# Causal attention in a decoder: two narrow query blocks of a head pair in one pair of score banks

## The edit

The scores of blocks 0 and 1 of a head pair, 128 and 256 keys wide, now lie side by side in one pair of banks. Both groups of products are issued together, VectorE waits for both and takes both maxima one behind the other, and ScalarE waits for both maxima. The other items keep a pair of banks each. `PLACE` gives an item's pair of banks and its first column, and `HELD_BY` how many items back the one lies whose exponentials have to be done before the pair is written again.

```diff
--- before.py
+++ after.py
@@ -1156,6 +1156,10 @@
 BLOCKS = (0, 1, 2, 3)
 
 
+PLACE = ((0, 0), (0, 2 * P), (1, 0), (0, 0), (1, 0), (1, 2 * P), (0, 0), (1, 0))
+HELD_BY = (2, 3, 3, 2, 2, 3, 3, 2)
+
+
 def stage_attention1(nc, g):
 
     with ExitStack() as ctx:
@@ -1206,6 +1210,13 @@
         def has_unit(i): return i < N
         def has_next(i): return i + 1 < N
         def has_last(i): return i >= 1
+        def heads(it):
+
+            k, first = PLACE[it]
+            return score[k][:, :, first:first + (BLOCKS[it % SB] + 1) * P]
+
+        def shared(it): return it + 2 if it % SB == 0 else it + 1
+
         def by_act(j, sb): return (j, sb) in ((0, 3),)
 
         def unit_of(i, it):
@@ -1292,16 +1303,16 @@
                 t, sb, p = ITEMS * i + it, BLOCKS[it % SB], it // SB
                 width = (sb + 1) * P
 
-                wait(pe, ex, 2 * (t - 1) + 4 * ITEMS * r)
+                wait(pe, ex, 2 * (t - HELD_BY[it] + 1) + 4 * ITEMS * r)
                 if it % SB == 0:
 
                     pe.wait_ge(pje, 3 * i + 2 + p + 6 * r)
                 for j in range(2):
                     h = slice(HD1 * j, HD1 * j + HD1)
-                    pe.matmul(score[t % 2][:, j, 0:width], q_s[i % 2][p][h, sb * P:(sb + 1) * P],
+                    pe.matmul(heads(it)[:, j, :], q_s[i % 2][p][h, sb * P:(sb + 1) * P],
                               k_s[i % 2][h, 0:width], start=True, stop=False)
                 for j in range(2):
-                    last = pe.matmul(score[t % 2][:, j, sb * P:width], g.ident16[:, :], causal[:, :],
+                    last = pe.matmul(heads(it)[:, j, sb * P:width], g.ident16[:, :], causal[:, :],
                                      start=False, stop=True)
                 last.then_inc(s_s, 1)
 
@@ -1346,8 +1357,10 @@
 
             def body(i, r):
                 for it in range(ITEMS):
-                    if has_unit(i):
+                    if has_unit(i) and it % SB != 1:
                         scores_of(i, r, it)
+                        if it % SB == 0:
+                            scores_of(i, r, it + 1)
                     back, it2 = unit_of(i, it - LAG)
                     if has_unit(back) and back >= 0:
                         turn_of(back, r, it2)
@@ -1395,11 +1408,11 @@
 
             def exp_of(i, r, it):
                 t, width = ITEMS * i + it, (BLOCKS[it % SB] + 1) * P
-                act.wait_ge(mx, t + 1 + 2 * ITEMS * r)
+                act.wait_ge(mx, ITEMS * i + shared(it) + 2 * ITEMS * r)
 
                 wait(act, tps, 2 * (t - RING + 1) + 4 * ITEMS * r)
                 for j in range(2):
-                    act.activation(prob[t % RING][:, j, 0:width], score[t % 2][:, j, 0:width], ACT.Exp,
+                    act.activation(prob[t % RING][:, j, 0:width], heads(it)[:, j, :], ACT.Exp,
                                    bias=nmax[:, t % RING, j:j + 1], accum_out=rsum[:, t % RING, j:j + 1]).then_inc(ex, 1)
 
             def copy_turn(i, r, it, j):
@@ -1444,8 +1457,8 @@
 
             def max_of(i, r, it):
                 t, width = ITEMS * i + it, (BLOCKS[it % SB] + 1) * P
-                dve.wait_ge(s_s, t + 1 + 2 * ITEMS * r)
-                dve.tensor_reduce(nmax[:, t % RING, :], score[t % 2][:, :, 0:width], AX_X, ALU.max,
+                dve.wait_ge(s_s, ITEMS * i + shared(it) + 2 * ITEMS * r)
+                dve.tensor_reduce(nmax[:, t % RING, :], heads(it), AX_X, ALU.max,
                                   negate=True).then_inc(mx, 1)
 
             def invert(i, r, it):
@@ -1463,8 +1476,10 @@
 
             def body(i, r):
                 for it in range(ITEMS):
-                    if has_unit(i):
+                    if has_unit(i) and it % SB != 1:
                         max_of(i, r, it)
+                        if it % SB == 0:
+                            max_of(i, r, it + 1)
                     back, it2 = unit_of(i, it - 1)
                     if has_unit(back) and back >= 0:
                         invert(back, r, it2)
```

## The computation

```python
x = x + _L0_attn_ref(_layernorm(x), ...)     # and the rest of layer 0
...
def _L1_attn_ref(x, Wq, Wk, Wv, Wo):
    HQ, HKV, HD = (16, 4, 64)
    G = HQ // HKV
    q = (x @ Wq).reshape(b, t, HKV, G, HD)
    k = (x @ Wk).reshape(b, t, HKV, HD)
    v = (x @ Wv).reshape(b, t, HKV, HD)
    scores = jnp.einsum('bqhgd,bkhd->bhgqk', q, k) / jnp.sqrt(jnp.float32(HD))
    causal = jnp.tril(jnp.ones((t, t), bool))
    scores = jnp.where(causal, scores, NEG)
    attn = jax.nn.softmax(scores, axis=-1)
    ctx = jnp.einsum('bhgqk,bkhd->bqhgd', attn, v).reshape(b, t, HQ * HD)
    return ctx @ Wo
...
x = x + _L1_attn_ref(_layernorm(x), L1_attn_Wq, L1_attn_Wk, L1_attn_Wv, L1_attn_Wo)
```

## Where the time went without the edit

| | |
|---|---|
| median of 3 runs | 1078.62 us (1075.86 to 1081.54) |
| the profiled execution | 1079.66 us, span 1077.8 us |
| TensorE busy (PE) | 950.1 us, 88% of the span |
| VectorE busy (DVE) | 789.2 us, 73% |
| ScalarE busy (ACT) | 626.8 us, 58% |
| GpSimd busy (POOL) | 468.2 us, 43% |
| granted clock of TensorE, mean | 0.917 |

### Profiler output for the unedited kernel

One profiled execution on the slowest core, in us unless ns is written; L12 is line 12 of the kernel. 1 busy time (PEld: TensorE's weight loads), 2 busy tenths in 40 slices (PEclk: granted clock), 3 DMA queues, 4 the chain that ended last, 5 costly groups with the idle time before them and its releaser, 6 DMA issues. The chain is left out here.

```text
span 1077.8 us, 21395 instructions
## 1 busy us (share of the span) xinstructions
PE 950.1 (88%) x6161; PEld 491.4 (46%) x6161; DVE 789.2 (73%) x1676; ACT 626.8 (58%) x1546; POOL 468.2 (43%) x715
## 2 busy tenths in 40 slices
PE   3679999999999997789969999999999997887197
PEld 2212233333323334456644555655565554566197
DVE  7788999999999986566646656665665665787554
ACT  3628888888888884312246556656656652333154
POOL 4221554454455462310025445545444553765544
PEclk9558999999999998699989999999999998787599
DMA  3000000000000000267260000000000000000240
GB/s 86 4 14 22 1 2 2 1 0 0 0 0 0 0 1 2 93 246 300 88 195 16 9 9 16 7 7 7 15 7 7 9 1 1 0 2 5 84 125 21
DMA packets 31773, 37.82 MB, mean 35 GB/s; under 512 B 11945, under 2 KB 28629, under 8 KB 30560
## 3 DMA queue, kind: packets, MB, share of 16 engines
q1 hardware_dynamic: 28672, 15.52, 5.4%
q0 software_dynamic: 3040, 21.55, 5.1%
HBM read 16.06 MB, written 21.45 MB: 35 GB/s over the span
## 5 line engine op out<-in xcount | busy, mean ns | idle before, releaser
L656 DVE TENSOR_REDUCE a_nmax<-a_rows 128x2 f32<-128x1024 f32 x256 | 299.2, 1218 | 14.6 <-PE a_rows L498 11.4
L795 ACT ACTIVATE a_probs<-a_turned 128x512 f32<-128x512 f32 x512 | 269.8, 604 | 44.0 <-PE a_turned L520 42.4
L1265 POOL TENSOR_TENSOR a_prob<-a_prob,a_rinv 128x256 f32<-128x256 f32 (+3 forms) x128 | 159.7, 1253 | 173.2 <-DVE a_rinv L1455 172.9
L1448 DVE TENSOR_REDUCE a_nmax<-a_score 128x2 f32<-128x256 f32 (+3 forms) x128 | 105.6, 825 | 124.9 <-PE a_score L1304 120.9
L1402 ACT ACTIVATE a_prob<-a_score,a_nmax 128x128 f32<-128x128 f32 (+3 forms) x256 | 132.5, 523 | 82.6 <-DVE a_nmax L1448 81.4
L520 PE MATMUL a_turned<-a_q,a_qk 32*128 32x512 bf16 x512 | 137.2, 391 | 6.0 <-ACT a_probs L795 4.4
L483 PE MATMUL a_acc<-a_probs,a_vg 128*32 128x512 f32 x1024 | 139.0, 615 | 0.8 <-ACT a_probs L795 0.7
L498 PE MATMUL a_rows<-a_qk 32*128 32x512 bf16 x512 | 111.9, 401 | 13.1 <-DVE a_nmax L656 5.9
L1301 PE MATMUL a_score<-a_k_s,a_q_s 64*128 64x384 f32 (+3 forms) x512 | 103.7, 481 | 2.2 <-ACT a_prob L1402 1.3
L520 PEld LDWEIGHTS a_turned<-a_q,a_qk 32*128 32x128 bf16 x512 | 35.2, 91 | 153.0 <-ACT a_probs L795 129.3
L1461 DVE COPY a_pt<-a_turn 128x128 f32<-128x128 f32 (+3 forms) x224 | 92.3, 448 | 1.4 <-PE a_turn L1315 1.4
(11 more groups left out here) (327 smaller groups left out, 1599.3 us busy)
## 6 DMA issues: line engine op xcount, KB each, us to landing
xs_sorted<-m_blank POOLq DMA_DIRECT2D x9, 1935.0 KB, 6.8
m_m_w<-L_ffn_w SPq DMA_DIRECT2D x8, 512.0 KB, 7.9
c_xs<-xs_sorted SPq DMA_DIRECT2D x23, 129.0 KB, 2.1
a_wq<-L_attn_Wq SPq DMA_DIRECT2D x16, 128.0 KB, 2.1
g_X<-x SPq DMA_DIRECT2D x4, 256.0 KB, 4.9
g_m_wgu<-L_ffn_gate_up_proj SPq DMA_DIRECT2D x8, 128.0 KB, 2.3
a_wk<-L_attn_Wk SPq DMA_DIRECT2D x32, 32.0 KB, 1.9
g_m_wdn<-L_ffn_down_proj SPq DMA_DIRECT2D x8, 64.0 KB, 2.7
```

Of the source, the lines that this page charges most:

```text
L656: dve.tensor_reduce(nmax[i % 2][:, p // 2, (p % 2) * 2:(p % 2) * 2 + 2], rows[n % 2][:, :, :], AX_X, ALU.max, negate=True).then_inc(row_ou ...
L795: act.activation(probs[:, (tb % 2) * 4 + j, :], turned[n % 3][:, :], ACT.Exp, scale=float(HD0) ** -0.5).then_inc(turn_out, 1)
L1265: pool.tensor_tensor(pr, pr, spread(rinv[:, t % RING, :], 2, width), ALU.mult).then_inc(scl, 1)
L1448: dve.tensor_reduce(nmax[:, t % RING, :], score[t % 2][:, :, 0:width], AX_X, ALU.max, negate=True).then_inc(mx, 1)
```

## Expected

TensorE, full in the second attention, was taken as the limit; late copies would idle it some 1.1 us at each of 31 narrow pairs, 34 us more, giving 1113 us, 8 times in 10 between 1097 and 1123.

## Measured

Run time went up by 3.9%.

| | before | after |
|---|---|---|
| median, 4 runs of each | 1079.71 us (1075.86 to 1081.54) | 1120.88 us (1117.51 to 1122.51) |
| ratio after to before, estimated over the runs | | 1.0389, 95% interval 1.036 to 1.0418 |
| span of the profiled execution | 1077.8 us | 1120.8 us |
| TensorE busy in the whole span | 950.1 us | 950.8 us |

The change makes the kernel 41.2 us slower. No engine got more work: TensorE is busy for the same 950 us, in a span that is 43 us longer. In the new program the lines of this attention have moved: L1312 is the score products, L1315 the causal mask, L1326 the transposes, L1461 the maxima, L1468 the reciprocals, L1474 VectorE's copies.

A forecast was written before the change was run, and what follows sets the result against it.

The forecast's parts named there:

- TensorE sets the time and has nothing to gain: Second attention: TensorE is busy 40.00 of 40 us, so an earlier score group gains it nothing.
- The other side that the prediction named: TensorE's full row hides waits; one hand-over fewer per pair saves 0.17 us 32 times, 1073 us; faster by over 0.5%: 0.05.
- VectorE's order holds the copy back: Narrow pairs: VectorE takes two maxima before reciprocal and copies, so the first copy is done 1.80 us after the causal product starts.
- only one group of transposes left to do meanwhile: TensorE at a narrow pair: transposes start 0.13 us after the causal product and last 0.61, so it is free at 0.74.
- The sum: Per narrow pair: copy done at 1.80 us, TensorE free at 0.74, still for 1.06, with hand-over 1.1; 31 times, 34 us.
- the hand-over: From VectorE's copy to TensorE's next transposes: raises the standstill per pair from 1.06 to some 1.1 us.
- the maxima's term: VectorE, first maximum to reciprocal: 0.34 us after a narrow maximum, plus 0.69 for the wider maximum.
- Late exponentials: Rival B of the experiments: block 0's exponentials and division come later and hold the transposes; no chance given.
- Shared banks and the common wait: Rival A of the experiments: score groups side by side in one bank pair, or waiting for both, cost time themselves; no chance given.

## Review

### Why the prediction was right in direction and cause, and 8 us short

The main cause of the 41.2 us (1079.71 to 1120.88) is a gap of 1.2 us on TensorE at each narrow pair, that is, at blocks 0 and 1 of a head pair. The transposes of one item (a block of both heads) have to wait until VectorE has copied the item before out of the transpose banks. The change puts that copy behind two maxima, which wait until the score products of both blocks are written, and it takes away the second block's products (its score group), which used to keep TensorE busy meanwhile. The trace after shows TensorE waiting for these copies for 36.2 us in all, 32 times, where the kernel before had one such wait, of 0.4 us. When only TensorE's own order was altered, so that a projection or an output product fills the gap, the changed kernel took 1088.87 us and the wait fell to 5.9 us.

**That TensorE sets the time and has nothing to gain was right.** It was busy for all of a stretch of 40 us in the attention before, and for 36.17 after, with the same total of 950 us. The other side that the prediction named, waits hidden in TensorE's full row that the pairing would save, for 1073 us, did not show: the new gap appeared in TensorE's waits at nearly its full size, 36.2 of 41.2 us, and the pairing saved nothing between the score groups but cost 0.10 us per pair.

**That VectorE's order holds the copy back was right.** The Trainium skill, page "PSUM — Partial Sum Buffer", section "Engine vs sequencer instructions", says that "ScalarE/VectorE/GpSimdE queues are strict FIFO". The traces agree: in the kernel after, the transposes ahead of a copy start at 704.71 and last 0.61 us, and the copy starts at 705.92, behind two maxima and a reciprocal. With VectorE's new order put alone into the kernel before, each block in its own banks, the loss was there (1126.49 us against 1078.19). With the copies put ahead of both maxima in the changed kernel, it took 1106.26.

**TensorE's own order has a share that the prediction did not set apart.** It counted that TensorE has only one group of transposes left to do meanwhile, but put the whole gap down to the late copies. With only the two score groups moved together, VectorE unaltered, the kernel took 1101.99 us against 1078.19: two groups of transposes follow each other directly, 0.99 us apart instead of 0.54, as the copy between them is covered by nothing. So a better order of VectorE alone is not seen to bring back the time before: neither its old order nor the copies ahead of both maxima did (1101.99 and 1106.26 us). The two effects do not add (24 and 48 us alone, 41 together), since both lengthen the same gap: issued together, the second score group is also done earlier, and its maximum with it: the reciprocal behind it starts 2.54 us after the first scores (703.31 to 705.85), with VectorE's order alone 2.65.

**The sum was short by 0.24 us per pair, 31 x 0.24 = 7.4 us.** The prediction took TensorE to stand still for 1.06 us, with the hand-over 1.1, at each of 31 pairs; the trace has 1.34 us more per pair. Counted from the start of the second score group's causal product (the one that adds the mask), the reciprocal follows the first maximum by 0.94 (predicted 1.03), and the transposes follow the start of the copies by 0.55 (predicted 0.37 and a hand-over of some 0.04). Together that puts them at 1.88 us instead of 1.80; by luck, the maxima's term, too long by 0.09, hid part of what the hand-over was short. TensorE would have been free at 0.67, as 0.13 and the 0.54 from one start to the next, and not at 0.74, for which the whole of an overlapping 0.61 was taken. The gap is therefore 1.21 us. Another 0.10 lies between the two score groups, which the sum left out: the second one starts 0.64 us after the first, where the transposes used to start after 0.54. 1113 us with 1097 to 1123 was forecast, and 1120.88 lies near the upper end.

**The rivals.** Late exponentials are no cause: in the changed kernel the transposes waited for the division once, 0.6 us, and their weight loads 3 times, 2.8 us in all, where the kernel before had 0.6 us, once, and 1.5 us, twice. With the maxima put behind the copies it was 11 times, 3.2 us, and 8 times, 6.3 us. Score banks that come free later are no cause: the weight loads of the score products waited for exponentials for 13.9 us before and for 12.9 after, 18 times each. Shared banks and the common wait cost little by themselves: with a projection or an output product put into the gap they remain, and the whole loss is 9.5 us. What the common wait does is to hold the first maximum back: the reciprocal starts 1.26 us after the second group's causal product (704.59 to 705.85), and 0.93 with VectorE's order alone (707.85 to 708.78). The Trainium skill, page "PSUM — Partial Sum Buffer", section "PSUM bank collisions raise a hardware error", says that a write by TensorE and a read by VectorE or ScalarE of one bank, in the same quadrant of 32 partitions, at the same time is an error, at other columns of the bank as well, and so is a read by both. No run here shows it, as all kernels with shared banks kept the common waits.

What stays open is small, and most of it lies outside this attention. From its first score products to its last output product the kernel before takes 339.1 us (564.83 to 903.95) and the changed kernel 380.0 (566.94 to 946.95), 40.9 more. With only the two score groups moved together it takes 357.7 (567.25 to 924.98), 18.6 more, and the 32 narrow pairs hold all of that (142.0 us against 123.4). The two profiled spans differ by 22.9 us (1077.8 and 1100.7); the other 4.3 lie before and behind the attention, where this order changes nothing, and no run tells what they are. With the copies ahead of both maxima the attention takes 364.0 us (564.29 to 928.31), 24.9 more; what goes beyond the 18.6 is not accounted for in full, though the transposes' longer waits for the division are part of it.

### What to carry to other kernels

Before work is grouped, look at what stood between the grouped pieces: here a copy on VectorE and a score group on TensorE each covered the other, and grouping both uncovered them at once. The limiting engine was full, so an earlier start of its inputs gained nothing, and the wait that the new order opened was paid nearly in full; price such a wait by the start times of the chain (from one start to the next), not by durations, which overlap. If the grouping is wanted all the same, put independent work of the limiting engine into the gap: the output product, 1.9 us long, hid it wholly, the projection of 1 us all but 0.30.

### What the runs showed of the hardware that was not expected

The score products of block 1 start 0.21 us after the causal product of block 0 when they follow it directly (703.74 to 703.95 in the kernel after), while transposes behind such a product start after 0.12 (704.59 to 704.71). It is not the shared bank: with the score groups issued together into banks of their own the distance is 0.22 us (706.53 to 706.75). What makes the difference was not tried; at 0.10 us per pair it is 3 of the 41 us.

From the start of two copies of 256 columns, 0.73 us together, to the first transpose that needs only the first of them, 0.55 us pass (705.92 to 706.47): half of the copies' time, taken as that of the first, and by this estimate 0.18 more for the hand-over from VectorE to TensorE.
